# Four graph layers on one core: where the numbers lie that the one-hots of layer 1 and of the first four rounds of layer 2 are compared with

## The edit

In layer 1 and in rounds 0 to 3 of layer 2, `build_onehots` compares with numbers that lie in a PSUM bank. DVE copies `K["iota_row"]` there once per layer and waits for the copy. In layer 1 the bank is the eighth. In layer 2 it is `rest`; in exchange, `combine` puts the weight's transpose and the fourth quarter of the product into `prod[0]`, one of the banks of the sums. So PE waits before `combine` until all sums of the round before are added (`S.added`), and behind it until ACT has copied the product out (`comb_ok`), which before it did only ahead of the round's first gates. Layer 0, the last round (`last_body`) and layer 3 still read `K["iota_row"]` from SBUF. The operation, its shapes and the edges' lanes (`K["rec"]`, SBUF) stay the same.

```diff
-def build_onehots(dve, K, S, q, cols):
-    dve.tensor_tensor(K["onehot"][:, q], K["iota_row"][:, None, 0:LANES].to_broadcast([128, HALF, LANES]),
+def build_onehots(dve, K, S, q, cols, numbers=None):
+    numbers = K["iota_row"] if numbers is None else numbers
+    dve.tensor_tensor(K["onehot"][:, q], numbers[:, None, 0:LANES].to_broadcast([128, HALF, LANES]),
                       K["rec"][:, cols, 1:2].to_broadcast([128, HALF, LANES]), ALU.is_equal).then_inc(S.onehot, 1)
...
@@ layer1
-        tr = bank("tr")
+        tr, numbers = bank("tr"), bank("numbers")
+        numbered = sem("numbered")
...
@@ layer1 and layer2, ahead of the DVE's turns
-            build_first(dve, K, S)
+            dve.tensor_copy(numbers[:, 0:SLOT], K["iota_row"][:]).then_inc(numbered, 1)
+            dve.wait_ge(numbered, 1)
+            build_first(dve, K, S, numbers)
...
@@ layer2
-        combined = [rh, nz, trs, rest]
+        combined = [rh, nz, trs, prod[0]]
+        numbers, numbered = rest, sem("numbered")
...
             def combine(rnd):
                 pe.wait_ge(raw_in, rnd * 16 + 16)
+                pe.wait_ge(S.added, rnd * CHUNKS + CREDIT)
                 for s in range(2):
                     for m in range(2):
-                        last = pe.transpose(rest[:, (m * 2 + s) * 128:(m * 2 + s + 1) * 128],
+                        last = pe.transpose(combined[3][:, (m * 2 + s) * 128:(m * 2 + s + 1) * 128],
...
                 last.then_inc(prod_ok, 1)
+                pe.wait_ge(comb_ok, rnd + 1)
...
-                    if turn.first is not None and turn.place_in_round(b) == 0:
-                        pe.wait_ge(comb_ok, rnd + 1)
...
-                act.copy(wt[:].rearrange("p m s -> p (m s)"), rest[:]).then_inc(wt_ok, 1)
+                act.copy(wt[:].rearrange("p m s -> p (m s)"), combined[3][:]).then_inc(wt_ok, 1)
...
@@ layer2, the body of rounds 0 to 3
-                            add_half(nc, dve, K, S, prod, turn, 4 * b + n, into)
+                            add_half(nc, dve, K, S, prod, turn, 4 * b + n, into, numbers)
```

More of the change, by code:

```diff
@@ L780, in sum_half, with build_first, add_half @@
     last.then_inc(S.summed, 1)
-def build_onehots(dve, K, S, q, cols):
-    dve.tensor_tensor(K["onehot"][:, q], K["iota_row"][:, None, 0:LANES].to_broadcast([128, HALF, LANES]),
+def build_onehots(dve, K, S, q, cols, numbers=None):
+    numbers = K["iota_row"] if numbers is None else numbers
+    dve.tensor_tensor(K["onehot"][:, q], numbers[:, None, 0:LANES].to_broadcast([128, HALF, LANES]),
                       K["rec"][:, cols, 1:2].to_broadcast([128, HALF, LANES]), ALU.is_equal).then_inc(S.onehot, 1)
-def build_first(dve, K, S):
+def build_first(dve, K, S, numbers=None):
     for q in range(AHEAD):
-        build_onehots(dve, K, S, q, slice(q * HALF, (q + 1) * HALF))
-def add_half(nc, dve, K, S, prod, turn, h, added_to):
+        build_onehots(dve, K, S, q, slice(q * HALF, (q + 1) * HALF), numbers)
+def add_half(nc, dve, K, S, prod, turn, h, added_to, numbers=None):
     cols = numbers_of(nc, dve, DVE, K["visits"][TILE_PART:TILE_PART + 1, :], turn.i * RING + h * HALF, HALF,
@@ L802, in add_half @@
         dve.tensor_tensor(into, into, of, ALU.add).then_inc(S.added, 1)
-    build_onehots(dve, K, S, (h + AHEAD) % ONEHOTS, turn.column((h + AHEAD) * HALF, HALF))
+    build_onehots(dve, K, S, (h + AHEAD) % ONEHOTS, turn.column((h + AHEAD) * HALF, HALF), numbers)
 def phase(nc, name):
@@ L1201, in body @@
                             add_half(nc, dve, K, S, prod, turn, 4 * b + n,
-                                     lambda col, p: (sums(col), p[0:LANES, 0:D]))
+                                     lambda col, p: (sums(col), p[0:LANES, 0:D]), numbers)
                         if n == 0 and now is not None:
```

## The program it belongs to

```python
edge_index = jnp.stack([src, dst])
x = _layernorm(x + L0(x, edge_index, ...))                   # mean of x[src] by dst, two products
x = _layernorm(x + L1(x, edge_weight1, ..., edge_type_8))    # hw[rel_type, src] * norm, summed by dst
x = _layernorm(x + L2(x, edge_index, ...))                   # five rounds of a gated unit
x = _layernorm(x + L3(x, edge_index, edge_attr_16, ...))     # an MLP on every edge

# a round of L2; h is 6250 x 256
m = h @ Wl
agg = segment_sum(m[src], dst)
gi = agg @ w_ih.T + b_ih
gh = h @ w_hh.T + b_hh
r, z = sigmoid(ir + hr), sigmoid(iz + hz)
ng = tanh(in_ + r * hn)
h = (1 - z) * ng + z * h
```

## The kernel as it stood

| | us |
|---|---|
| median of three runs | 10440.35 |
| lowest, highest | 10436.05, 10442.25 |
| profiled execution, its own time | 10440.14 |
| its span, first to last instruction | 10438.4 |
| mean granted TensorE clock | 0.859 |
| POOL busy | 7688.4 (74%) |
| PE busy | 6050.5 (58%) |
| DVE busy | 5555.6 (53%) |
| ACT busy | 2368.0 (23%) |

### Its profile

How to read it: one execution, slowest core, us unless ns; L and a number is a source line. 1 busy time by engine, 2 the same in 40 slices (tenths; PEclk the granted TensorE clock), 3 DMA queues, 4 the chain that set the end, 5 groups by cost and what they waited for, 6 DMA issues and landing times. The chain is left out here.

```text
span 10438.4 us, 153670 instructions
## 1 busy us (share of the span) xinstructions
PE 6050.5 (58%) x34176; PEld 5099.6 (49%) x34177; DVE 5555.6 (53%) x13829; ACT 2368.0 (23%) x6727; POOL 7688.4 (74%) x7913
## 2 busy tenths in 40 slices
PE   0000005444344447775777577767777677779998
PEld 0000003333233336664666466656666566668887
DVE  9994304444344435553555355535555455556666
ACT  1000001111233301111111111111111133336665
POOL 5777777777777777777777777777777766667776
PEclk9999996777555579997999799978998899989999
DMA  2000012222222223332333233323333333322223
GB/s 68 2 2 2 12 42 75 75 74 68 73 59 58 58 76 109 108 109 80 109 108 109 80 109 108 108 81 107 108 109 91 95 94 91 90 66 64 62 64 54
DMA packets 403418, 797.45 MB, mean 76 GB/s; under 512 B 145741, under 2 KB 226610, under 8 KB 402459
## 3 DMA queue, kind: packets, MB, share of 16 engines
q0 software_dynamic: 315136, 680.42, 23.8%
q10 hardware_dynamic: 58500, 64.01, 2.1%
q1 hardware_dynamic: 29461, 49.78, 1.5%
HBM read 703.92 MB, written 89.78 MB: 76 GB/s over the span
## 5 line engine op out<-in xcount | busy, mean ns | idle before, releaser
L715 POOL DMA_INDIRECT rows<-state_table,rec x3920 | 3837.4, 979 | 1359.7 <-issue 1173.0
L778 PE MATMUL l_prod<-rows,onehot 128*125 x11648 | 3045.5, 416 | 2847.2 <-SPq L727 2044.0
L802 DVE TENSOR_TENSOR agg<-agg,l_prod 125x256 f32 (+2 forms) x5824 | 2234.2, 384 | 3524.4 <-PE l_prod L778 2667.7
L778 PEld LDWEIGHTS l_prod<-rows,onehot 128*125 128x125 f32 x11648 | 2264.8, 228 | 3405.3 <-issue 3154.6
L784 DVE TENSOR_TENSOR onehot<-iota_row,rec 128x500 f32<-128x500 f32 x1465 | 986.8, 674 | 82.0 <-PEq L114 82.0
L314 POOL DMA_INDIRECT slots_table<-rec_stage,row_stage x784 | 768.5, 980 | 308.3 <-issue 246.7
L1727 POOL DMA_INDIRECT l_gathered<-xcol_table,l_slots x832 | 797.1, 958 | 264.4 <-issue 251.4
L715 POOL DMA_INDIRECT rows<-in_x_dram,rec x784 | 756.4, 965 | 277.1 <-issue 229.5
L715 POOL DMA_INDIRECT rows<-rel_table,rec x784 | 756.9, 965 | 248.0 <-issue 238.6
L1314 PE MATMUL l_rh<-state,w_hh_t 128*128 x4000 | 627.5, 294 | 1.8 <-ACT l_ng L1452 1.8
L1314 PEld LDWEIGHTS l_rh<-state,w_hh_t 128*128 128x128 f32 x4000 | 587.6, 213 | 17.7 <-ACT l_ng L1452 3.4
(11 more groups left out here) (323 smaller groups left out, 8738.1 us busy)
## 6 DMA issues: line engine op xcount, KB each, us to landing
rows<-state_table,rec POOLq DMA_INDIRECT x3920
rel_table<-l_relrow ACTq DMA_DIRECT2D x50, 500.0 KB
state_table<-l_row ACTq DMA_DIRECT2D x200, 125.0 KB
slots_table<-rec_stage,row_stage POOLq DMA_INDIRECT x1120, 2.1
l_gathered<-xcol_table,l_slots POOLq DMA_INDIRECT x832
rows<-in_x_dram,rec POOLq DMA_INDIRECT x784
rows<-rel_table,rec POOLq DMA_INDIRECT x784
slots_table<-fill SPq DMA_DIRECT2D x8, 936.0 KB
```

The costliest lines, as they stand in the source:

```text
L715: pool.indirect_dma_start(out=K["rows"][:, r, 0:width], out_offset=None, in_=table, in_offset=bass.IndirectOffsetOnAxis(ap=K["rec"][:, c, ...
L778: last = pe.matmul(p[0:LANES, 0:width], K["onehot"][:, h % ONEHOTS, k, :], rows[:, bass.ds(at[k], width)], start=True, stop=True)
L802: dve.tensor_tensor(into, into, of, ALU.add).then_inc(S.added, 1)
```

## On the chip

Faster: a run takes 1.1% less time than it did.

The changed kernel took 10321.31 us at the median of four runs (10320.98 to 10324.28), the kernel before 10440.99 (10436.05 to 10442.25). The ratio is 0.9887, with a 95% interval of 0.987 to 0.9904. The profiled execution took 10321.04 with a span of 10319.3, so the span fell by 119.1 us where 116.5 were forecast.

The account below looks back on a forecast made before the run. POOL's gathers, held by DVE comparisons with two SBUF inputs, were taken to bound the kernel in rounds 0 to 3 and layer 1. Savings 101 + 14.5 + 1 = 116.5 us gave 10324 us, range 10302 to 10352.

Parts of the forecast that it names:

- What bounds the kernel: In rounds 0 to 3 and layer 1, POOL runs without a stop, so every shortening of its instructions comes off the span.
- A gather is held by two SBUF inputs, not by one with PSUM: A gather reading its row numbers is held at its start by such DVE instructions; a comparison holds for 0.54 us.
- The comparisons of rounds 0 to 3, 101 us: Layer 2: gathers lose 116.0 us, mean over median; 15 stays with the gate instructions, so 101 us are saved.
- random starts: Rounds 0 to 3: a hold w costs w x w / (2 x 1.25); comparisons 97 us, gates 20, sum 117.
- rival B: Rounds 0 to 3: each tile's gates come to hit one gather, 58 us; time 10367, chance 0.07.
- Layer 1, 14.5 us: Gathers lose 16.5 us; the first gather beside the memset and other two-input instructions keep their part; 14.5 saved.
- The scatters, 1 us: Late scatters have the same hold, (963 - 958) x 199 = 1.0 us, all of it saved.
- The comparison's own time, the copy, the two waits: 0: DVE's comparison from PSUM is no longer; the copy and both waits in combine are covered by other work; cost 0.
- The last round keeps its length: Layer 2's last round, comparing from SBUF with the ring full, begins earlier but stays at 1148 us.
- Rival D: Last round: denser work before it lowers PE's clock; at 0.75 it costs 200 us, time 10524, chance 0.03.
- The rule of the Trainium skill that spoke against the change: Two-tensor VectorE instructions take only the read interface, so gathers are not held; time would stay at 10440.
- the 15 us for the gates: Rounds 0 to 3: holds left by each tile's three gate instructions, taken near the random value of 20, possibly 0 to 58.

Follow-up runs that it names:

- the twins: Changed kernel with each comparison of layer 1 and rounds 0 to 3 preceded by an added one, reading numbers from SBUF (10508.08 us) or PSUM (10413.13 us).
- the kernel with two halves: Kernel before with each comparison of layers 0 and 1 and all rounds done by two instructions of 250 numbers, all from SBUF; 10412.77 us, ratio 0.9973.
- Layer 1 alone: Changed kernel with PSUM numbers in layer 1 only; layer 2 compares from SBUF, bank still moved; 10429.36 us, ratio 0.9989.
- the kernel with the bank alone: Changed kernel with every comparison reading numbers from SBUF again, keeping the copy, moved bank and two waits; 10445.7 us, ratio 1.0003.
- the comparison twice: Changed kernel with the same comparison added ahead of each one in layer 1 and rounds 0 to 3, reading numbers from SBUF; 10508.08 us.

## Looking back

### Why the prediction was right

- *What bounds the kernel.* Right: the span fell by what the holds of POOL's gathers had cost, and no wait for the ring appeared in rounds 0 to 3. In layer 1 it did twice, for 2.0 us.
- *A gather is held by two SBUF inputs, not by one with PSUM.* Right, and isolated by the twins: 1003 against 951 ns with the same work. In the changed kernel 554 gathers begin in a comparison and none is held by it. That the gather is reading its row numbers while it is held stays a reading; no run takes these numbers from elsewhere.
- *The comparisons of rounds 0 to 3, 101 us.* Measured 103.4 with the scatters, but the two terms behind it were off. The random starts gave 97 us for the comparisons and 20 for the gates; the trace of the kernel before has 110.6 and 7.5, so the sum that "agrees with the 116.0" did so by two errors of some 13 us that cancelled. The rest was forecast at 15 us and measured 13.8. It was not what the change left behind: the gates' holds grew from 7.5, since the gathers came to start elsewhere. That is rival B's way, for 6 us of its 58. Without their holds the gathers took 2965.5 us before and 2966.9 in the change, which cost 1.4 us. So 110.6 less 6.3 and 1.4 gives the 102.9 us that the gathers lost.
- *Layer 1, 14.5 us.* Mean less median went from 16.5 us to nothing. I had kept 1.2 for the first gather beside the memset and 1 for the tile's other instructions. The 1.2 was misread. In the changed kernel the memset lies beside that gather just as before, from 0.37 us ahead of its start to 0.75 behind it, and the gather takes 0.97. What is gone is the comparison that began 0.67 us into the gather, where the copy now stands. In the kernel before the gather's extra 1.19 us end 0.10 us before that comparison does, and the same holds in the kernel with two halves, where the comparison is shorter and the gather took 1.868 in place of 2.131. Why this one gather, the first after POOL's start of a block, is held by a comparison that began after it stays open. Layer 1 alone measured 12.3 us with an interval of some 10 either way, so the trace tells more here than the times.
- *The scatters, 1 us.* (963 - 960) x 199 = 0.6.
- *The comparison's own time, the copy, the two waits: 0.* Right by 671 ns, and by the kernel with the bank alone, 1.0003.
- *The last round keeps its length.* Right: 1149 us at 0.92 with 177.0 us of ring waits. Rival D, the clock, did not come: rounds 0 to 3 ran at a mean granted clock of 0.91.
- *The rule of the Trainium skill that spoke against the change* (a two-tensor instruction does not stall a DMA of GpSimd's queue) does not hold for these gathers: 383 of the 536 that begin in such a comparison are held in the kernel before. Its other sentence, that such an instruction contends with a GpSimd instruction that reads SBUF, holds. That the lock lasts the whole instruction does not quite. In the kernel before a held gather is let go 0.126 us ahead of the comparison's end at the median, and nine in ten of them at 0.123 to 0.131. The longest holds agree, for 500 numbers (1.474 - 0.949 = 0.53 of 0.67 us) and for 250 (0.27 of 0.41).
- *Where my method was luckier than it looks.* Random starts gave 117 us for a measured 116.0 by the two errors above, and missed by 66 of 163 with the comparison twice and by 21 of 63 with it halved. POOL and DVE follow each other's events, so w x w over twice the pitch is a size, not a sum. The forecast held because it took the total from the gathers' own mean less median, and used the random starts only to split it. That the 15 us for the gates came near the measured 13.8 is luck.

### What to carry to other kernels

Where one engine runs without waits, compare the mean of its instructions with their median: the difference times the count is what others do to it, and the timeline beside the longest ones names them. Before spending a PSUM bank on it, ask of each stretch who sets the pace: the same cure was worth 103 us in rounds 0 to 3, 12 to 14 in layer 1 and nothing in layer 0. Short instructions hold less than long ones: with each comparison in two halves its holds fell from 110.6 to 48.7 us, to 0.44 of what they were, where the length squared gives 0.58. But the split costs DVE's fixed time again, and where the consumers set the pace it made the kernel slower. And do not take what remains as fixed: with the long holds gone, the gathers moved and met the gates more often.

### What the runs showed of the hardware that I had not expected

- A comparison as `tensor_scalar` with one SBUF tensor and a scalar per partition holds gathers for far less than one with two tensors (10.8 us in rounds 0 to 3 against 110.6), and is itself stretched, from 280 to as much as 524 ns, when it begins 0.47 to 0.75 us into a gather.
- A DVE instruction holds a gather only if the gather begins while it runs; the one exception seen is layer 1's first gather, above. In rounds 0 to 3 of the kernel before 544 gathers were already running when a comparison with two SBUF inputs began; the longest of them took 957 ns.
- The median gather differs from execution to execution, 946 or 949 ns in rounds 0 to 3, on one and the same chip: on the second chip 946 with the `tensor_scalar` and 949 in the three other kernels. Over 3136 gathers 3 ns are 9 us, as much as some of the effects that are compared here. Why it differs, and why the kernel before was 13 us slower on that chip, no trace shows.
- With DVE's work some 0.7 us longer a half, the ring filled in rounds 2 and 3 of the profiled execution, and the runs of one kernel spread from 10370 to 10461 us. That such a kernel is unsteady because the pace passes from POOL to its consumers is likely, but one trace of ten runs does not show it.
